# The FFN's epsilon and sign-of-the-mean steps moved from VectorE to ScalarE in a one-core Mamba and FFN tower

## The edit

Adding epsilon to the variance and negating the mean become two ScalarE activations, planned in ScalarE's slot s+7. VectorE keeps only the statistics and their aggregation, and each half-chunk gets its own six-column tile for the statistics. GpSimd's `rstd` waits for ScalarE's two steps instead of VectorE's.

```diff
@@ plan
             pool.put(s + 8, "rstd", c, n)
+            act.put(s + 7, "eps", c, n)
             act.put(s + 8, "norm", c, n)
@@ tiles
-        ln = ra.cut([6])
+        lns = [ra.cut([6]) for _ in range(TBB)]
@@ GpSimd, rstd
-                pool.wait_ge(stats_ready, TBB * c + tb + 1)
+                pool.wait_ge(eps_added, 2 * (TBB * c + tb + 1))
@@ ScalarE
+                if name == "eps":
+                    act.wait_ge(stats_ready, TBB * c + n + 1)
+                    nc.scalar.activation(moments[n][:, 1:2], moments[n][:, 1:2], ACT.Copy, bias=EPS).then_inc(eps_added, 1)
+                    nc.scalar.activation(moments[n][:, 0:1], moments[n][:, 0:1], ACT.Copy, scale=-1.0
+                                         ).then_inc(eps_added, 1)
@@ VectorE
                     dve.wait_ge(h2_ready[n], 16 * (c + 1))
-                    nc.vector.bn_stats(ln[:, 0:6], h2[c % 2][:, n, :]).then_inc(bn_part, 1)
+                    if c > 0:
+                        dve.wait_ge(stats_ready, TBB * (c - 1) + n + 1)
+                    nc.vector.bn_stats(lns[n], h2[c % 2][:, n, :]).then_inc(bn_part, 1)
 
                     dve.wait_ge(bn_part, TBB * c + n + 1)
-                    nc.vector.bn_aggr(moments[n][:, 0:2], ln[:, 0:6]).then_inc(var_ready, 1)
-                    dve.wait_ge(var_ready, TBB * c + n + 1)
-                    nc.vector.tensor_scalar(moments[n][:, 1:2], moments[n][:, 1:2], EPS, None, ALU.add
-                                            ).then_inc(stats_part, 1)
-                    nc.vector.tensor_scalar(moments[n][:, 0:1], moments[n][:, 0:1], -1.0, None, ALU.mult
-                                            ).then_inc(stats_ready, 1)
+                    nc.vector.bn_aggr(moments[n][:, 0:2], lns[n]).then_inc(stats_ready, 1)
```

More of the change, by code:

```diff
@@ L419, in lm_tower_kernel @@
         h2_ready = [sem(f"h2_with_residual{tb}") for tb in range(TBB)]
-        stats_part = sem("ln_stats_part")
         stats_ready = sem("ln_stats_ready")
         bn_part = sem("ln_bn_stats_ready")
-        var_ready = sem("ln_variance_ready")
+        eps_added = sem("ln_epsilon_added")
         rstd_part = sem("ln_rstd_part")
@@ L1071, in step @@
             def step(name, c, n):
-                if name == "h2":
+                if name == "eps":
[3 more added lines that the diff above has]
+                                         ).then_inc(eps_added, 1)
+                elif name == "h2":
                     act.wait_ge(filled, FILLED["op", c, n])
```

## The computation

```python
def _layernorm(x, axis=-1, eps=1e-05):
    m = jnp.mean(x, axis=axis, keepdims=True)
    v = jnp.var(x, axis=axis, keepdims=True)
    return (x - m) / jnp.sqrt(v + eps)
...
h = softmax(table, axis=1)[x]                      # x: (2, 2048) token ids, h: (2, 2048, 512)
h = h + _L0_attn_ref(_layernorm(h, axis=-1), ...)  # selective scan, 1024 channels x 16 states
h = h + _L0_ffn_ref(_layernorm(h, axis=-1), ...)   # ghost_linear gate, up, down: 512 -> 1376 -> 512
```

## Baseline

| | before |
|---|---|
| measured, median of 3 | 2429.32 us (2427.45 to 2429.45) |
| profiled execution | 2427.11 us, span 2425.3 us |
| VectorE (DVE) busy | 2210.1 us, 91% |
| TensorE (PE) busy | 2178.5 us, 90% |
| GpSimd (POOL) busy | 1780.6 us, 73% |
| ScalarE (ACT) busy | 1640.4 us, 68% |
| chain that ended last | DVE 48%, issue 19%, PE 16%, POOL 10%, ACT 4%, DMA 2% |

### Its profile

How to read it: one execution, slowest core, us unless ns; L and a number is a source line. 1 busy time by engine, 2 the same in 40 slices (tenths; PEclk the granted TensorE clock), 3 DMA queues, 4 the chain that set the end, 5 groups by cost and what they waited for, 6 DMA issues and landing times.

```text
span 2425.3 us, 33906 instructions
## 1 busy us (share of the span) xinstructions
PE 2178.5 (90%) x11323; PEld 1588.1 (65%) x11352; DVE 2210.1 (91%) x1783; ACT 1640.4 (68%) x4349; POOL 1780.6 (73%) x1631
## 2 busy tenths in 40 slices
PE   7999998657989898998989898989898989898999
PEld 3666666545757585757576767676666666676756
DVE  6888888999999999999999999999999999999940
ACT  3767875756767676767676767676767776776632
POOL 0111110568899999999999989899999999999932
PEclk9999999656999999999999999999999999999999
DMA  4333335213122222222121213131313131313000
GB/s 150 109 128 109 108 115 185 87 42 89 47 84 70 72 71 71 85 61 92 52 92 48 100 45 105 36 105 35 105 35 105 36 113 38 107 40 100 23 14 13
DMA packets 90452, 189.15 MB, mean 78 GB/s; under 512 B 12206, under 2 KB 45614, under 8 KB 90278
## 3 DMA queue, kind: packets, MB, share of 16 engines
q1 hardware_dynamic: 76454, 153.44, 19.2%
q0 software_dynamic: 9216, 25.17, 4.6%
q10 hardware_dynamic: 4608, 8.39, 0.9%
HBM read 143.47 MB, written 43.50 MB: 77 GB/s over the span
## 4 chain that ended last, share of the span: by engine, by line
DVE 48%; issue 19%; PE 16%; POOL 10%; ACT 4%; DMA 2%; DVEq 0%; POOLq 0%; SPq 0%; ACTq 0%
DVE psum L1313 38%; POOL work L691 7%; DVE work L1326 6%; PE psum L773 4%; PE psum L869 2%; PE psum L887 2%; PE psum L881 2%; DMA work<-token_r,work 1%; DVE work L1237 1%; PE psum L800 1%; PE psum L790 1%; ACT work L1018 1%; DVE work L1246 1%; PE psum L909 1%; POOL work L672 1%
## 5 line engine op out<-in xcount | busy, mean ns | idle before, releaser
L691 POOL TENSOR_TENSOR work<-work 128x1024 f32<-128x1024 f32 x512 | 1227.0, 2401 | 67.7 <-DVE psum L1313 35.5
L1313 DVE TENSOR_TENSOR_SCAN psum<-psum,work 128x1024 f32<-128x1024 f32 x512 | 1171.4, 2288 | 0.0
L1140 ACT ACTIVATE psum<-work,small 128x255 f32<-128x255 f32 x2048 | 845.8, 458 | 0.0
L909 PE MATMUL psum<-ident,work 128*128 128x128 f32 x4096 | 595.7, 293 | 200.1 <-DVE work L1326 200.0
L909 PEld LDWEIGHTS psum<-ident,work 128*128 128x128 f32 x4096 | 498.1, 150 | 385.2 <-DVE work L1326 231.7
L1326 DVE TENSOR_TENSOR work<-psum,work 128x1024 f32<-128x1024 f32 x512 | 625.4, 1221 | 43.5 <-DVE psum L1313 1.9
L881 PE MATMUL psum<-work,ffw 128*128 128x256 f32 x2816 | 650.1, 379 | 0.8 <-ACT work L1085 0.8
L881 PEld LDWEIGHTS psum<-work,ffw 128*128 128x128 f32 x2816 | 516.2, 190 | 67.2 <-issue 6.7
L1056 ACT ACTIVATE small<-psum 128x4 f32<-128x4 f32 x448 | 77.2, 172 | 444.4 <-DVE work L1326 443.4
L887 PE MATMUL psum<-ffw,work 128*128 128x512 f32 x704 | 323.4, 593 | 0.0
L773 PE MATMUL psum<-ident,work 128*128 128x128 f32 x2048 | 242.8, 278 | 22.8 <-DVE work L1229 22.8
(11 more groups left out here) (108 smaller groups left out, 1594.0 us busy)
## 6 DMA issues: line engine op xcount, KB each, us to landing
work<-bc SPq DMA_DIRECT2D x128, 512.0 KB, 4.2
work<-chan SPq DMA_DIRECT2D x64, 512.0 KB, 3.5
chan<-work SPq DMA_DIRECT2D x32, 512.0 KB, 4.4
chan<-work SPq DMA_DIRECT2D x16, 1024.0 KB, 7.2
work<-widx SPq DMA_DIRECT2D x16, 512.0 KB, 3.6
out<-work ACTq DMA_DIRECT2D x32, 256.0 KB, 2.0
ffw<-in_wT SPq DMA_DIRECT2D x2, 2048.0 KB, 10.6
work<-ids_a SPq DMA_DIRECT2D x8, 256.0 KB, 3.5
```

The source lines that it names most:

```text
L691: ins = nc.gpsimd.tensor_tensor(dbu[at % ND], dtu[pair % 2][:, e % 2, :].rearrange("p (a t) -> p a t", a=1).broadcast_to([P, QN, TB]), b_r ...
L909: mm = nc.tensor.matmul(p_yt[:, e % 2, b2, :], hc[at % NG][:, i, P * b2:P * b2 + P], ident[:], is_transpose=True, start=(q % QP == 0 and i ...
L1140: nc.scalar.activation(hq[at % 2][:, i, 1:TB], tiles[pair % 2][:, e % 2, 0, 1:TB], ACT.Exp, scale=a_neg[:, n:n + 1]).then_inc(da_ready, 1)
L1313: nc.vector.tensor_tensor_scan(h, h, dbu[at % ND].rearrange("p i t -> p (i t)"), 0.0, ALU.mult, ALU.add).then_inc(scanned, 1)
```

## Measured

The edit hardly moved the run time (-0.25%).

| | before | after |
|---|---|---|
| measured, median of 11 | 2428.08 us (2427.41 to 2429.45) | 2422.67 us (2420.36 to 2423.67) |
| ratio, 95% interval | | 0.9975 (0.9966 to 0.9984) |
| profiled execution | 2427.11 us, span 2425.3 us | 2422.77 us, span 2421.0 us |
| chain, DVE / POOL | 48% / 10% | 51% / 5% |

The account below looks back on a forecast made before the run. VectorE was taken to set the pace from 620 to 2350 us. Saving 0.24 x 32 = 7.7 us, with 2 us taken as lost, gave 2429.3 - 5.7 = 2423.6 us, range 2416 to 2432.

Parts of the forecast that it names:

- VectorE sets the pace, and a pair costs about 0.24 us: VectorE's queue behind each aggregation: removing two one-column operations saves about 0.24 us on each of 32 half-chunks, 7.7 us.
- ScalarE has room for two more operations: ScalarE's slot s+7: two added operations of about 0.17 us fit in idle time, usually over 0.3 us.
- GpSimd would wait for ScalarE up to 3.6 us where it is ahead: GpSimd's rstd, twice a chunk: waits up to 3.6 us for ScalarE's steps where ahead, none where late.
- 2 us of 7.7 would be lost, to later gathers: GpSimd's later rstd and the residual gathers VectorE's statistics wait for: 2 us of the 7.7 us saving taken as lost.
- The way to the other side, gathers pushed past the statistics: VectorE waits 1 us more at half the gathers, 0.5 us at the rest: 24 us, about 2445 us; slower: 0.15.

## Looking back

### Why the prediction was right, and where one term was not

The prediction was 2423.6 us, and the kernel took 2422.67 us, where the kernel before took 2428.08. The main cause is VectorE's time. It sets the pace of the scan stage, and the change takes 0.25 us a half-chunk from its queue, 7.5 us over the 30 half-chunks of that stage, of which 5.4 us arrived. With an idle pair of one-column operations put back on VectorE, and everything else of the change kept, the kernel took 2427.75 us, the time of before (2428.66 in those rounds); with ScalarE's two steps left out altogether it took 2422.33 us, the time of after (2422.67).

- **VectorE sets the pace, and a pair costs about 0.24 us and not the 0.30 us of its two durations.** Right, with a slip in the count: the prediction took 32 half-chunks, but two of them lie behind the last scan, and the stretch behind it is 103.8 us long before and after. So the term was 30 x 0.25 = 7.5 us and not 7.7. From the aggregation's start to the product's it was 0.35 us before and is 0.10 us after. The two operations of 0.15 and 0.14 us overlap each other and the product; their starts are 0.07 us apart. A wait is part of the saving: the first of the pair starts 0.21 us after the aggregation's start, because it waits for its result, where the product, which needs nothing of it, starts after 0.10 us. So 0.11 us of the 0.25 belong to the dependence and 0.14 to the two operations.
- The Trainium skill, on the page "VectorE: DVE Perf Modes", section "Rules for kernel authors", advises to "Minimize op *count*, not sems" in a chain of VectorE operations. The trace agrees on the count: a pair less took 0.25 us from the queue, a pair more added 0.25. It adds that for operations as short as these the wait on the result ahead was 0.11 of the 0.25 us, so which operation is moved counts too.
- **ScalarE has room for two more operations.** Right. They took 0.187 us each, a little over the 0.17 us assumed, and their starts are 0.09 us apart. The Trainium skill, page "VectorE: DVE Perf Modes", section on the TRN2 errata, gives ScalarE 224 cycles at 1.2 GHz plus one a column; by that a one-column operation would be an estimated 0.188 us, and the trace agrees.
- **GpSimd would wait for ScalarE up to 3.6 us where it is ahead, and nothing where it is late.** Right in kind, and it was late mostly. Before the change its power step, rstd, started 3.9 us or more behind the aggregation in 24 of 30 half-chunks, while ScalarE's second step starts 3.1 to 3.4 us behind it. GpSimd waited 4 times, 11.2 us in all and 4.4 us at most. The prediction had ScalarE done 4.1 us behind the aggregation; it was done at about 3.5, because its slot began 0.25 us sooner with the pair gone and the two steps started 1.9 us into the slot and not 2.2. By the 4.1 us GpSimd would have had to wait at many more half-chunks.
- **2 us of 7.7 would be lost, to later gathers.** The size was right by luck, the place was wrong. The prediction leaned on 19.3 us that VectorE already waited for gathers; 15.9 of them are one wait behind the last scan, and between 440 and 2320 us it was 3.4 us. That fell to 2.7 us. The difference between 30 x 0.25 = 7.5 us and the measured 5.4 lies in delays before the product (1.5 us more) and in waits for TensorE before the gate's multiplication (1.6 us more), less 0.8 us that the statistics started sooner. The waits for TensorE have a plain reading: TensorE is busy 90% of the span too, and a VectorE that comes earlier meets it sooner. The runs go with it, but do not prove it: in the kernel after there are four such waits, 1.4 us in all, without ScalarE's steps 2.7 us, and with one idle pair put back 0.3 us; with two pairs there is a single one of 1.4 us. The delays before the product are 0.46 to 0.49 us each, and it is VectorE's own instructions that place them. Three kernels with the same instructions on VectorE, the one after, the one without ScalarE's steps and the one with rstd a slot earlier, have them at the same eight places, though the last took 45.6 us longer. The kernel before has four, and they are the same four with rstd a slot earlier there. One idle pair gives six and two pairs give seven, all but the first at other places. Here is one of the eight in the three kernels, in slot 23 of chunk 7:

```profile
1353.08 1.22 DVE L1328 TENSOR_TENSOR work<-psum,work 128x1024 f32<-128x1024 f32 x1 [0.46 <-DVE psum L1315]
1354.29 1.22 DVE L1327 TENSOR_TENSOR work<-psum,work 128x1024 f32<-128x1024 f32 x1 [0.46 <-DVE psum L1314]
1377.11 1.23 DVE L1328 TENSOR_TENSOR work<-psum,work 128x1024 f32<-128x1024 f32 x1 [0.46 <-DVE psum L1315]
```

  What the engine does in these 0.46 us stays open. The profiled execution after also came to its first scan 1.1 us later than the one before (449.34 against 448.25 us); the kernel before with rstd a slot earlier came to it at 449.64, so the change is not needed to explain it.
- **The way to the other side, gathers pushed past the statistics, about 24 us of loss.** It did not happen, but it is real, and larger than it was priced. With rstd one slot earlier behind ScalarE's steps, GpSimd waited in all 30 half-chunks, 80.5 us in all, VectorE then waited 41.8 us for gathers, and the kernel took 2468.22 us. The same shift with VectorE doing the steps took 2428.26 us. So the change is free because GpSimd comes late: where it waits for ScalarE, rstd starts 3.6 us behind the aggregation, and in the other 26 half-chunks it came to it at 3.9 to 4.8 us. There is a second margin behind this one, as short waits of GpSimd do no harm: with two idle pairs put on VectorE they came to 14.3 us at 13 half-chunks, and VectorE's waits for gathers stayed at 2.5 us.

### What to carry to other kernels

On the engine that sets the pace, price a short operation by the distance of the starts around it, with and without it, not by its duration, and count the wait on its predecessor. When a small step moves to another engine's queue, look in the trace when its consumer now arrives: if it comes later than the new producer will be done, the move is free; if it comes earlier at every turn, everything in the consumer's queue is late, and a gather behind it can cost many times what was saved (here 45.6 us against 5.4). A static plan that hides such a margin should be checked again whenever a slot is moved. And when a wait is read as slack or as a risk, look where it lies: one wait behind the stage made 15.9 of 19.3 us here.

### What was not expected of the hardware

Cost and gain of the same pair were not alike: one pair taken away brought 5.4 us, one added to the old load cost 10.4 us (2427.75 to 2438.11), though each is 7.5 us in VectorE's queue. Taken away, it brought waits of VectorE that ate 2.1 us; of the 10.4, about 1 us is waits, 0.9 lie behind the last scan, and about 0.9 are the spread of the executions. The delays of 0.46 to 0.49 us between a scan and its product follow VectorE's own instructions and not the time: eight in the kernel after, four in the kernel before, at the same places also where the kernel took 45.6 us longer. And a shift of one 0.56 us operation by one slot, free in one kernel (2428.26 us), cost 45.6 us in the other.
